# A four-layer graph network: GpSimd's rest between gathers, one memset at every third gather in place of two at every fifth

## What was changed

The rest becomes one memset of 1024 bytes per lane (`idle`) in place of that one and a second of 384 bytes (`idle_end`), and it stands ahead of every third gather of a round, counted from the round's first, in place of every fifth. The counts of the semaphore `rested` follow. A near round can hold 28 gathers, which gives 10 rests in place of 6, and a far one 46, which gives 16 in place of 10; where a list is shorter, the rests that fall away are only counted.

```diff
--- before.py
+++ after.py
@@ -16,7 +16,7 @@
 NEAR_CUTS = [5, 6, 8, NEAR_POOL]
 FAR_CUTS = [12, 14, 17, FAR_POOL]
 STRIDE = 8320
-BURST = 5
+BURST = 3
 NAT = 4
 CT = 4
 SGG = 2
@@ -183,7 +183,6 @@
         IDXG = sb("IDXG", [P, NT, TOPK], u16)
         idx_extra = sb("idx_extra", [P, TOPK], u32)
         tsc = sb("tsc", [P, 2, 6])
-        idle_end = sb("idle_end", [P, 384], u8)
         lane = sb("lane", [P, 1])
         eps_col = sb("eps_col", [P, 1])
 
@@ -515,10 +514,9 @@
             NO_REST = None
 
             def rest(so_far, held):
-                pool.wait_ge(rested, so_far + (2 * rests(0, held) + 2))
+                pool.wait_ge(rested, so_far + (rests(0, held) + 1))
                 pool.sem_inc(carrier["pool"], 1)
                 pool.memset(idle, 0).then_inc(rested, 1)
-                pool.memset(idle_end[:, :], 0).then_inc(rested, 1)
 
             def own_gathers(ring, rows, index, done, so_far):
                 for k in range(ring.shape[1]):
@@ -535,7 +533,7 @@
                         share = most * (k + 1) // count - most * k // count
                         gather(ring[:, k, :], rows, index[:, k:k + 1], done, 16 * share)
                     if so_far is not NO_REST and rests(held + count, held + most):
-                        pool.sem_inc(rested, 2 * rests(held + count, held + most))
+                        pool.sem_inc(rested, rests(held + count, held + most))
                 if len(cuts) == 1:
                     leaf(cuts[0])
                     return
@@ -566,14 +564,14 @@
             for s in range(SGG):
                 pool.wait_ge(table_stored[s], 16)
             pool.wait_ge(head_stored, 16)
-            pool.memset(idle, 0).then_inc(rested, 2)
+            pool.memset(idle, 0).then_inc(rested, 1)
             with pool.Fori(0, (NG - 2) // 2) as i:
                 for k in range(2):
                     n = pool.value_load(CTL[0:1, 0, bass.ds(i * 2 + (k + 1), 1)], min_val=1, max_val=NEAR_POOL)
-                    near_gathers(k, n, i * 2 + (k + 1), i * (4 * RESTS_N) + 2 * k * RESTS_N)
+                    near_gathers(k, n, i * 2 + (k + 1), i * (2 * RESTS_N) + k * RESTS_N)
             n = pool.value_load(CTL[0:1, 0, NG - 1:NG], min_val=1, max_val=NEAR_POOL)
-            near_gathers(NG - 2, n, NG - 1, 2 * (NG - 2) * RESTS_N)
-            NEAR_RESTS = 2 * (NG - 1) * RESTS_N
+            near_gathers(NG - 2, n, NG - 1, (NG - 2) * RESTS_N)
+            NEAR_RESTS = (NG - 1) * RESTS_N
 
             for s in range(SGG, LATE):
                 pool.wait_ge(table_stored[s], 16)
@@ -606,9 +604,9 @@
                 for k in range(2):
                     n = pool.value_load(CTL[0:1, 1, bass.ds(i * 2 + (k + 1), 1)], min_val=1, max_val=FAR_POOL)
                     far_gathers(k + 1, n, i * 2 + (NG + k + 2), i * 2 + (k + 2),
-                                i * (4 * RESTS_F) + (2 * (k + 1) * RESTS_F + NEAR_RESTS))
+                                i * (2 * RESTS_F) + ((k + 1) * RESTS_F + NEAR_RESTS))
             n = pool.value_load(CTL[0:1, 1, NG - 1:NG], min_val=1, max_val=FAR_POOL)
-            far_gathers(NG - 1, n, 2 * NG, NG, 2 * (NG - 1) * RESTS_F + NEAR_RESTS)
+            far_gathers(NG - 1, n, 2 * NG, NG, (NG - 1) * RESTS_F + NEAR_RESTS)
 
         @block.tensor
         def _(pe):
```

## The program it belongs to

```python
h = jnp.maximum(_layernorm(x, axis=-1), 0.0)
x = x + _L0_gnn_ref(..., h, adj, ...)      # (a*adj + (1-a)*I) @ h, scaled, @ W.T + b, relu
h = jnp.maximum(_layernorm(x, axis=-1), 0.0)
x = x + _L1_gnn_ref(h, adj, W)             # Moebius form, adj @ (gamma * XW)
h = jnp.maximum(_layernorm(x, axis=-1), 0.0)
x = x + _L2_gnn_ref(h, adj, W, b, 32):
    h = jnp.einsum('ni,oi->no', x, W) + b
    _, topk_idx = jax.lax.top_k(adj, top_k)
    h_agg = jnp.max(h[topk_idx], axis=1)   # the maximum over 32 gathered rows
h = jnp.maximum(_layernorm(x, axis=-1), 0.0)
x = x + _L3_gnn_ref(h, adj, W, b)          # (I + adj), scaled on both sides, @ x, then @ W
```

## Baseline

| | us |
|---|---|
| median of 3 runs | 3626.33 (3624.27 to 3626.52) |
| the profiled execution, its own time | 3631.82 |
| the profiled execution, its span | 3629.0 |
| GpSimd (POOL) busy in the span | 2566.9 |
| TensorE (PE) busy in the span | 3340.5 |
| GpSimd's memsets of line 520 (212 of them) | 205.4 |
| GpSimd's gathers of line 509 into D from idx_own (624 of them) | 622.3 |

### Profiler output for the unedited kernel

One profiled execution on the slowest core, in us unless ns is written; L12 is line 12 of the kernel. 1 busy time (PEld: TensorE's weight loads), 2 busy tenths in 40 slices (PEclk: granted clock), 3 DMA queues, 4 the chain that ended last, 5 costly groups with the idle time before them and its releaser, 6 DMA issues.

```text
span 3629.0 us, 76473 instructions
## 1 busy us (share of the span) xinstructions
PE 3340.5 (92%) x29444; PEld 3318.6 (91%) x29444; DVE 2569.3 (71%) x5491; ACT 1608.4 (44%) x3554; POOL 2566.9 (71%) x2448
## 2 busy tenths in 40 slices
PE   6999999999999999999999999950889999999894
PEld 6999999999999999999999999950889999999894
DVE  6688888878888888530157656656688878888766
ACT  5777887887787887331221212222111111112124
POOL 3999998998998999200088776756888888888500
PEclk9999999999999999999999999985999999999997
DMA  6999999999999999888899999961788998889781
GB/s 208 392 398 390 386 380 365 388 381 359 385 380 363 388 387 380 307 292 289 295 336 331 333 327 331 329 219 41 270 291 309 326 320 313 291 309 337 264 295 49
DMA packets 401324, 1155.22 MB, mean 318 GB/s; under 512 B 36717, under 2 KB 56110, under 8 KB 401006
## 3 DMA queue, kind: packets, MB, share of 16 engines
q1 hardware_dynamic: 360096, 1082.21, 80.8%
q0 software_dynamic: 31360, 64.29, 5.8%
q10 hardware_dynamic: 9550, 4.69, 0.4%
HBM read 874.19 MB, written 276.86 MB: 317 GB/s over the span
## 4 chain that ended last, share of the span: by engine, by line
PE 67%; DVE 19%; POOL 5%; issue 3%; ACT 2%; DMA 2%; DVEq 1%; POOLq 0%; ACTq 0%; SPq 0%
PE psU L670 20%; PE psT L754 19%; PE psT L658 9%; PE psT L786 8%; PE psU L754 6%; DVE agg L1697 4%; DVE HT L1693 3%; PE psU L786 3%; POOL D L509 2%; DVE D L1484 2%; POOL D L501 1%; DVE GR L1856 1%; DVE W L1697 1%; DMA adj_turned<-ATS 1%; POOL ATS L509 1%
## 5 line engine op out<-in xcount | busy, mean ns | idle before, releaser
L501 POOL TENSOR_TENSOR D<-D,iota 128x512 f32<-128x512 f32 x1024 | 1312.9, 1314 | 105.0 <-ACT D L913 83.6
L670 PE MATMUL psU<-HB,ATS 128*128 128x129 f32 x8192 | 1005.8, 276 | 19.3 <-ACT ATS L906 15.7
L670 PEld LDWEIGHTS psU<-HB,ATS 128*128 128x128 f32 x8192 | 957.1, 192 | 28.2 <-ACT ATS L906 20.0
L786 PE MATMUL psT<-ATS,PIECES 128*128 128x129 f32 x6144 | 788.1, 279 | 143.9 <-ACT ATS L1072 74.0
L786 PEld LDWEIGHTS psT<-ATS,PIECES 128*128 128x128 f32 x6144 | 742.0, 195 | 149.8 <-issue 111.6
L1484 DVE MAX8 D<-D 128x8 f32<-128x512 f32 x1024 | 643.0, 683 | 242.9 <-POOL D L501 235.1
L754 PE MATMUL psT<-GR,PIECES 128*128 128x129 f32 x6144 | 769.9, 275 | 1.1 <-issue 1.1
L509 POOL DMA_INDIRECT D<-h_table,idx_own x624 | 622.3, 997 | 170.0 <-issue 150.2
L754 PEld LDWEIGHTS psT<-GR,PIECES 128*128 128x128 f32 x6144 | 727.2, 192 | 1.3 <-issue 1.3
L906 ACT ACTIVATE ATS<-psT 128x512 f32<-128x512 f32 x1024 | 556.0, 596 | 252.2 <-PE psT L658 207.9
L913 ACT ACTIVATE D<-PIECES 128x1024 f32<-128x1024 f32 x512 | 543.9, 1062 | 35.3 <-DVE D L1484 35.3
(11 more groups left out here) (412 smaller groups left out, 2870.7 us busy)
## 6 DMA issues: line engine op xcount, KB each, us to landing
PIECES<-adj_turned SPq DMA_DIRECT2D x512, 1024.0 KB
PIECES<-in_adj SPq DMA_DIRECT2D x256, 1024.0 KB
adj_turned<-ATS SPq DMA_DIRECT2D x512, 512.0 KB, 7.7
D<-h_table,idx_own POOLq DMA_INDIRECT x624
h_table<-HB ACTq DMA_DIRECT2D x8, 512.0 KB, 6.6
D<-h_table,idx_pool POOLq DMA_INDIRECT x215, 2.4
out_x<-X SPq DMA_DIRECT2D x3, 1024.0 KB, 5.1
ATS<-h_table,idx_pool POOLq DMA_INDIRECT x117
```

The source lines that it names most:

```text
L501: pool.tensor_tensor(key, key, iota[:, :], ALU.mult).then_inc(keyed, 1)
L670: last = nc.tensor.matmul(sum4(r), AT[K % NAT][:, b * GROUP + r * P:b * GROUP + (r + 1) * P], HB[:, j, :], start=(j == 0 and r % 2 == 0), ...
L786: last = nc.tensor.matmul(acc(h, r), block_of(slot, b, r), Hc[par][:, jj, :], start=(jj == 0 and opens(r)), stop=(jj == CT - 1 and closes(r)))
```

## Expected

The prediction took TensorE and VectorE to set the pace outside two stretches where the chain of waits runs along GpSimd's gathers. Dearer rests there add 6 us, giving 3632 us, range 3621 to 3648.

## On the chip

Change in run time: +0.95%.

| | median, us | lowest to highest |
|---|---|---|
| before, 6 runs | 3625.3 | 3622.95 to 3627.87 |
| after, 6 runs | 3659.0 | 3657.14 to 3662.85 |

The ratio is 1.0095, with a 95% interval of 1.0082 to 1.0108: the change costs 34 us. The profiled execution after took 3657.6 us with a span of 3655.2 us, so the two profiled executions differ by only 26 us (the one before lies 6 us above its median).

The account below looks back on a forecast made before the run.

Parts of the forecast that it names:

- the gathers held up: Gathers of line 509 from idx_own, averaging 1005 ns: shorter bursts might give back 1 or 2 us of their delay.
- The price of one rest: GpSimd's rest between gathers: 1.18 us with two memsets, 0.83 us with one; a cycle of three gathers 4.6 us.
- How much of the rests' price lies on the path: Only rests where the wait chain follows the gathers count: 47 x 0.83 - 28 x 1.18 = 6 us more.
- the two stretches: 2500 to 2632 and 2970 to 3057 us, where the chain of waits runs along the gathers, with 28 rests.
- The rival in the prediction: Gathers issued close together delay each other and the last landing; bursts of three return over 6 us: 3616 us; faster: chance 0.18.

## Looking back

### Why the prediction was wrong

The change makes the kernel 34 us slower (3659.0 us in place of 3625.3) because GpSimd, which gathers back to back through the whole stage of the far rounds, needs 33.9 us more there for the same 554 gathers, and the stage had only a few us of slack. 15.3 us of that are rests (189 of 0.83 us in place of 120 of 1.18). 17.8 us are "holds", gathers held up by VectorE: the time of the 554 gathers above 0.947 us each goes from 20.3 to 38.1 us, and 32.9 of the 38.1 (19.1 of the 20.3) fall in VectorE's masked additions. The holds are the larger cause in the time, too: with the masks of these additions moved from SBUF to PSUM in both kernels, which leaves 4.0 and 2.9 us of holds, the same change costs 7.6 us (3630.4 against 3622.8) in place of 34. The forecast was 3632 us, with 3621 to 3648 as its range; the step that put the measured time outside it is the one on the gathers held up.

- **The price of one rest: right.** It was put at 0.97 + 0.16 - 0.30 = 0.83 us, and a cycle of three gathers at 4.6 us. After the change a cycle without holds runs from the memset of 2728.07 us to that of 2732.66, which is 4.59 us.

```profile
2728.07 0.96 POOL L519 MEMSET D<- 128x1024 uint8 x1
2729.20 0.95 POOL L508 DMA_INDIRECT D<-h_table,idx_pool  x1 [0.17 <-POOL D L519]
2730.45 0.95 POOL L508 DMA_INDIRECT D<-h_table,idx_pool  x1 [0.30 <-issue]
2731.71 0.96 POOL L508 DMA_INDIRECT D<-h_table,idx_pool  x1 [0.30 <-issue]
2732.66 0.98 POOL L519 MEMSET D<- 128x1024 uint8 x1
```

- **The gathers held up: wrong in sign, and the step that failed.** The prediction saw that gathers from idx_own lasted 1005 ns where undisturbed ones take 0.94 to 0.97 us, did not ask what held them, and hoped for 1 or 2 us back from shorter bursts; its sum has nothing for them. They took 17.8 us more. What holds them is VectorE's masked addition with both inputs in SBUF: a gather that starts in it ends 0.81 to 0.83 us after it. With the masks moved to PSUM, and GpSimd's instructions unchanged, the holds of the changed kernel fell from 38.1 to 4.0 us and its time from 3659.0 to 3630.4 us. With the rest cut to 928 bytes, so that all rests cost as much as before, the kernel still took 3646.9 us.
- **How much of the rests' price lies on the path: too small, by an estimate.** The prediction charged the new price only to the two stretches, 219 us together, where the chain of waits ran along the gathers, and let TensorE and VectorE hide the rest: 6 us. But in the trace of before GpSimd waited for others only some 3 us in the 880 us from 2560 to 3440, which the prediction passed over in half a sentence ("GpSimd hardly waits there"). Charged to all 189 rests the term is 15 us, and the forecast about 3641 us, still inside the range. No run has the dearer rests with the holds of before. The nearest is the changed kernel with rests of 928 bytes: 25.4 us more of holds, at the same price of all rests, cost 20.4 us, and at that rate 15.3 us would cost an estimated 12. Where GpSimd does wait, less arrives: with the masks in PSUM and the rests of before it waited 17.1 us, and the dearer rests cost 7.6 us, near the forecast's 6. The chain moved to GpSimd: its share of gathers, memsets and issue time from 2560 to 3400 us is 94% after the change.
- **Which half of the change brings the holds.** It is the single memset, not the distance. One memset at every fifth gather has 37.7 us of holds; two memsets at every third have 20.4 us. From the start of the single memset to the next gather 1.13 us pass, with both memsets 1.48 us; the additions last 1.01 us on average. Before the change, in 59 of 136 additions from 2500 to 3440 us (43%) no gather starts at all, after it in 34 of 136 (25%). With one memset at every fifth gather it is 34 of 138 (25%), with both at every third 55 of 124 (44%): the share goes with the length of the rest.
- **What stays open.** The length of the rest alone does not give these numbers. With additions at random moments, an addition of 1.01 us would meet no gather's start in about a third of the cases both before (2.4 us of each cycle of 7.45) and after (1.55 us of each 4.59). So before the change the two engines kept step better than chance, and after it worse. A tile's work on VectorE, about 8.1 us with two such additions, is close to a cycle of five gathers with one hold (the held gathers of before at 2702.53, 2710.59 and 2718.79 us are one per tile), which might keep them in step. That was not tested and cannot be the whole reason: with both memsets at every third gather a cycle takes 4.9 us, and the holds are as small, 20.4 us. Why the long rest keeps the engines in step is not shown.
- **The rival in the prediction** (bursts delay each other's landing, and shorter ones give back more than 6 us, 3616 us) found nothing to support it: two memsets at every third gather brought 82 us more for 81 us of rests.
- **How near the limit the kernel before was.** Taking its holds away gave 4 us, and taking the second memset away gave 8 us, though GpSimd's own work shrank by 17 and by 25 us (42 us of rests less 17 of new holds). The difference became waiting, 17 and 18 us in place of 3. Less GpSimd time gains little there; more of it costs most of its amount: 25.4 us of holds cost 20.4 us, and 82 us with both memsets at every third gather cost 83 us.

### What to carry to other kernels

Before counting an engine's extra time off the path, add up how long it waited for others in that stage: if it hardly waited, as GpSimd here with 3 us in 880, expect most of the extra time to count. When one instruction has two durations, find out what the other engines run during the long ones, for a change of the time between them can nearly double the holds, from 20.3 to 38.1 us here. An idle instruction between gathers is not only time: if it keeps gathers from starting inside another engine's instruction, shortening it gives back less than it saves.

### What the runs showed of the hardware

- An indirect DMA of 128 rows keeps GpSimd for 0.95 us, but one that starts while VectorE adds two SBUF operands ends 0.81 to 0.83 us after that addition (84 cases after the change). One that starts in the addition's first 0.04 us keeps its 0.95 us, and the addition lasts longer, 1.15 us in place of 1.09 (four such cases after the change, two of them in additions of 1.09 us). With one of the operands in PSUM the same additions, 1.00 us on average, hold it no more (956 ns for the group that had 1059).
- A GpSimd memset of bytes costs 0.436 us for 384 per lane, 0.889 us for 928 and 0.969 us for 1024, and none was stretched by an addition: of the 26 that start in one after the change, none lasts over 0.98 us.
